# Attention kernel: two groups per slot, and PSUM banks shared anew between its stages

**Profile.** How to read it: one execution, slowest core, us unless ns; L and a number is a source line. 1 busy time by engine, 2 the same in 40 slices (tenths; PEclk the granted TensorE clock), 3 DMA queues, 4 the chain that set the end, 5 groups by cost and what they waited for, 6 DMA issues and landing times.

```text
span 423.3 us, 13499 instructions; the slowest of 8 cores (420.9 to 423.3 us)
## 1 busy us (share of the span) xinstructions
PE 411.4 (97%) x4828; PEld 363.4 (86%) x4828; DVE 359.7 (85%) x818; ACT 298.4 (70%) x1342; POOL 301.7 (71%) x581
## 2 busy tenths in 40 slices
PE   8899999999999999999999999999999999999985
PEld 7776889898998989899898989989898998877764
DVE  1888888988899898988889888998889988777776
ACT  4944766866786686777678667766867776678883
POOL 4913878778767877877787787687778776666672
PEclk9999999999999999999999999999999999999999
DMA  7426665766756676656656766665766545455672
GB/s 182 136 84 163 149 171 155 188 159 182 189 150 167 169 190 181 169 150 174 179 159 192 182 169 174 163 157 166 196 178 167 157 101 134 129 149 151 166 179 98
DMA packets 104948, 68.26 MB, mean 161 GB/s; under 512 B 71857, under 2 KB 88498, under 8 KB 104882
## 3 DMA queue, kind: packets, MB, share of 16 engines
q1 hardware_dynamic: 104882, 67.40, 60.6%
HBM read 17.04 MB, written 16.78 MB: 80 GB/s over the span
## 4 chain that ended last, share of the span: by engine, by line
PE 86%; POOL 4%; ACT 3%; DVE 3%; DMA 2%; issue 1%; SPq 0%; DVEq 0%
PE s_banks L558 15%; PE o_bank L594 15%; PE t_banks L572 12%; PE qk_bank L533 10%; PE qk_bank L534 7%; PE qk_bank L535 6%; PE vru_banks L544 6%; PE vru_banks L545 6%; PE vru_banks L546 6%; ACT attn L329 2%; POOL x_lo L262 2%; DMA x_in<-x 2%; POOL attn L273 1%; DVE neg_max L407 1%; DVE qk L378 1%
## 5 line engine op out<-in xcount | busy, mean ns | idle before, releaser
L273 POOL TENSOR_SCALAR attn<-attn,row_inv,unary 128x128 f32<-128x128 f32 x504 | 219.0, 451 | 99.6 <-DVE row_inv L413 99.6
L329 ACT ACTIVATE attn<-s_banks,neg_max 128x128 f32<-128x128 f32 x472 | 165.8, 377 | 95.6 <-DVE neg_max L407 94.7
L329 ACT ACTIVATION_READ_ACCUMULATOR attn<-s_banks,neg_max 128x1 f32 x472 | 101.9, 216 | 0.0
L378 DVE TENSOR_TENSOR qk<-qk_bank,offset 128x512 f32<-128x512 f32 x128 | 88.3, 690 | 15.4 <-PE qk_bank L535 6.3
L407 DVE TENSOR_REDUCE neg_max<-s_banks 128x4 f32<-128x512 f32 x118 | 75.9, 684 | 21.7 <-PE s_banks L558 21.7
L262 POOL TENSOR_TENSOR x_lo<-x_in,x_hi 128x512 fp32r<-128x512 f32 x64 | 81.6, 1279 | 14.7 <-ACT x_hi L305 14.6
L394 DVE TENSOR_TENSOR vr<-vru_banks,bvru 128x512 f32<-128x512 f32 x120 | 81.2, 677 | 4.4 <-PE vru_banks L546 3.0
L594 PE MATMUL o_bank<-v,attn_t 128*64 128x64 f32 x2048 | 73.8, 225 | 1.1 <-ACT attn_t L323 0.7
L594 PEld LDWEIGHTS o_bank<-v,attn_t 128*64 128x64 f32 x2048 | 65.0, 138 | 9.1 <-issue 1.7
L544 PE MATMUL vru_banks<-wvru_hi,x_lo 128*128 128x258 f32 x240 | 68.9, 287 | 2.1 <-DVE u_logit L400 1.2
L323 ACT COPY attn_t<-t_banks 128x512 f32<-128x512 f32 x123 | 68.2, 632 | 2.3 <-PE t_banks L572 2.3
(11 more groups left out here) (65 smaller groups left out, 437.9 us busy)
## 6 DMA issues: line engine op xcount, KB each, us to landing
x_in<-x SPq DMA_DIRECT2D x64, 256.0 KB, 3.5
qk<-qk SPq DMA_DIRECT2D x128, 128.0 KB, 2.9
v<-vr SPq DMA_DIRECT2D x128, 128.0 KB, 3.1
out<-o_sb SPq DMA_DIRECT2D x64, 256.0 KB, 2.7
wvru<-w_vru SPq DMA_DIRECT2D x1, 129.0 KB, 2.1
wqk<-w_qk SPq DMA_DIRECT2D x1, 128.0 KB, 5.1
b_row<-b_vru SPq DMA_DIRECT2D x1, 1.0 KB
bqk<-b_qk SPq DMA_DIRECT2D x1, 2.0 KB, 4.9
```

What stands on the lines that cost most here:

```text
L273: last = nc.gpsimd.tensor_scalar(attn[:, c % ATTN_RING, g, b, :], attn[:, c % ATTN_RING, g, b, :], row_inv[:, c % ROW_RING, g, b:b + 1], u ...
L329: last = nc.scalar.activation(attn[:, c % ATTN_RING, g, b, :], score_banks(c)[:, g * BANK + b * N:g * BANK + (b + 1) * N], ACT.Exp, bias=n ...
L378: nc.vector.tensor_tensor(qk[:, s % QK_RING, which, :, 0:NH + 1:2, :].rearrange("p b g f -> p g b f"), qk_bank[:, :].rearrange("p (b g f) ...
```

**Old kernel.**

- time, median of 3 runs: 425.55 us (423.89 to 425.67)
- profiled execution, its time: 425.1 us
- its span, slowest core: 423.3 us
- TensorE busy: 411.4 us (97%)
- VectorE busy: 359.7 us (85%)
- ScalarE, GpSimd busy: 298.4 us (70%), 301.7 us (71%)
- granted TensorE clock: 1.00 in every stage
- TensorE from 60 to 360 us: 300.00 us busy of 300.00
- from the scores of one slot to those of the next: 6.09 us (201.68 to 207.77)
- chain that ended last: TensorE 86% of the span

**Computes.**

```python
# inputs 2048 x 128 x 128 (batch, features, embedding), float32; 2 heads of 64
unary = inputs @ unary_w.T + unary_b
unary_weight = softmax(unary, axis=1).reshape(bs * n_head, -1, 1)
query = (inputs @ wq_w.T + wq_b).reshape(bs * n_head, -1, dph)
key   = (inputs @ wk_w.T + wk_b).reshape(bs * n_head, -1, dph)
value = (inputs @ wv_w.T + wv_b).reshape(bs * n_head, -1, dph)
mu_query = query - query.mean(axis=1, keepdims=True)
mu_key   = key - key.mean(axis=1, keepdims=True)
pair_weight = softmax(einsum('bnd,bmd->bnm', mu_query, mu_key) / sqrt(dph), axis=2)
output = ((unary_weight + pair_weight) @ value).reshape(bs, -1, attn_dim)
output = output + inputs @ res_w.T + res_b
```

**Change tried.** From slot 0 to slot 55 the slots go by twos. TensorE does the scores of two groups, their two output products, then values and projections of two groups in turn, then the transposes of two groups. The other engines and the DMA queue get the same order by pairs. Scores of odd groups use s_banks and those of even groups t_banks; transposes of even groups use vru_banks and of odd groups t_banks; the first half of the values uses vru_banks and the second s_banks; outputs of even groups go through qk_bank and of odd groups through o_bank; the small steps of a span use o_bank. The last eight slots stay single, with other banks. The rings of the values are shifted by one.

```diff
+        SINGLE = GROUPS - SPAN
+        LATE = SINGLE - 3
         def value_banks(u, pair):
-            return s_banks if u < SPAN and pair == 1 else vru_banks
+            return s_banks if pair == 1 else vru_banks
         def score_banks(c):
-            return vru_banks if late(c) and c % 2 == 1 else s_banks
+            if c % 2 == 1:
+                return s_banks
+            return vru_banks if late(c) else t_banks
+        def turn_banks(d):
+            return vru_banks if d % 2 == 0 and not late(d) else t_banks
+        def output_bank(d):
+            return qk_bank if d % 2 == 0 and d < LATE - 2 else o_bank
...
 # DMA queue
+            for s in range(0, SINGLE, 2):
+                if s >= 2:
+                    token_values(s - 3)
+                for t in (s + SPAN + X_RING, s + SPAN + X_RING + 1):
+                    if exists(t):
+                        load_on(t)
...
+                    store(s - 5)
...
+                    store(s - 4)
+                cross(s)
+                cross(s + 1)
...
 # GpSimd
+            for s in range(0, SINGLE, 2):
...
+                    weights(s - 3)
...
+                    weights(s - 2)
+                for a in (s + SPAN + 2, s + SPAN + 3):
...
+                        low_part(a)
...
 # ScalarE
+            for s in range(0, SINGLE, 2):
+                for c in (s - 3, s - 2):
+                    if exists(c):
+                        exponentials(c, 0)
+                        exponentials(c, 1)
+                if s % SPAN == 0:
+                    token_exponentials(s)
+                for a in (s + SPAN + 2, s + SPAN + 3):
+                    if exists(a):
+                        split(a)
+                for t in (s - 3, s - 2):
+                    if exists(t):
+                        attn_t_copy(t, 0)
+                        attn_t_copy(t, 1)
...
 # VectorE
+            def token_maxima(s):
+                dve.wait_ge(u_turned, span(s))
+                nc.vector.tensor_reduce(u_neg_max[:, :], logits_turned(s),
+                                        AX.X, ALU.max, negate=True).then_inc(u_max_ready, 1)
...
+            for s in range(0, SINGLE, 2):
+                j, ca, cb, da, db, ua, ub = s % SPAN, s - 3, s - 2, s - 5, s - 4, s + SPAN, s + SPAN + 1
+                if exists(ca):
+                    maxima(ca)
+                if exists(cb):
+                    maxima(cb)
+                if exists(ca):
+                    inverse(ca, 0)
+                if exists(da):
+                    output(da)
+                if exists(db):
+                    output(db)
+                if exists(ca):
+                    inverse(ca, 1)
+                values(ua, 0)
+                wait(dve, offset_ready, span(s))
+                centre(s, QUERY)
+                if exists(cb):
+                    inverse(cb, 0)
+                values(ua, 1)
+                if j == 2:
+                    token_weights_copy(s)
+                centre(s, KEY)
+                if j == 0:
+                    token_maxima(s)
+                if j == SPAN - 2:
+                    offsets(s + 2, s)
+                if exists(cb):
+                    inverse(cb, 1)
+                values(ub, 0)
+                centre(s + 1, QUERY)
+                values(ub, 1)
+                if j == 0:
+                    token_weights(s)
+                centre(s + 1, KEY)
...
 # TensorE
             def weighted(d):
...
+                wait(pe, o_copied, d if d >= LATE - 1 else d - 1)
+                if output_bank(d) is qk_bank:
+                    pe.wait_ge(qk_copied, 2 * (d + 4))
...
+            for s in range(0, SINGLE, 2):
+                j, ua, ub = s % SPAN, s + SPAN, s + SPAN + 1
+                if exists(s - 3):
+                    scores(s - 3)
+                if exists(s - 2):
+                    scores(s - 2)
...
+                    weighted(s - 5)
+                if exists(s - 4):
+                    weighted(s - 4)
+                values(ua, 0)
+                wait(pe, o_copied, s - 3)
+                project(s, QUERY)
+                values(ua, 1)
+                if j == 2:
+                    turn_token_weights(s)
+                project(s, KEY)
+                if j == 0:
+                    pe.wait_ge(vru_copied, 2 * (s + SPAN))
+                    turn_logits(s)
+                if j == SPAN - 2:
+                    span_means(s, ub)
+                values(ub, 0)
+                project(s + 1, QUERY)
+                values(ub, 1)
+                project(s + 1, KEY)
+                if exists(s - 3):
+                    turn_attn(s - 3, 0)
+                    turn_attn(s - 3, 1)
+                if exists(s - 2):
+                    turn_attn(s - 2, 0)
+                    turn_attn(s - 2, 1)
```

More of the change, by code:

```diff
@@ L141, in attention_kernel, with span_bank, logits_turned, means @@
         unary_turned, unary_copied = sem("unary_turned"), sem("unary_copied")
[L143 to L146, removed]
+        def span_bank(s):
+            return o_bank if 0 <= s < SINGLE else t_banks[:, 0:BANK]
+        def logits_turned(s):
+            return span_bank(s)[0:SPAN_BS, 0:NH * F].rearrange("p (h n) -> p h n", h=NH)
+        def means(s):
+            return span_bank(s)[:, 0:2 * NH * SPAN_BS].rearrange("p (w n) -> p w n", w=2)
+        def weights_turned(s):
+            return span_bank(s)[:, 0:NH * SPAN_BS].rearrange("p (g b) -> p g b", g=NH)
         DMA = 16
@@ L226, in _ @@
                 load(t)
-            for s in range(FIRST, GROUPS + 5):
-                e, ahead = s - 5, s + SPAN + X_RING
-                if exists(s - 3) and s % 2 == 1:
+            for s in range(FIRST + 1, 0):
+                load_on(s + SPAN + X_RING)
+            for s in range(0, SINGLE, 2):
+                if s >= 2:
                     token_values(s - 3)
-                if exists(e):
-                    sp.wait_ge(o_copied, e + 1)
-                    sp.dma_start(out[e], o_sb[:, e % OUT_RING, :, :]).then_inc(out_stored[e % OUT_RING], DMA)
-                if exists(s):
[L238 to L248, removed]
+                for t in (s + SPAN + X_RING, s + SPAN + X_RING + 1):
+                    if exists(t):
+                        load_on(t)
+                if exists(s - 5):
+                    store(s - 5)
[3 more added lines that the diff above has]
+                cross(s + 1)
+            for s in range(SINGLE, GROUPS + 5):
+                if s % 2 == 0 and exists(s - 3):
+                    token_values(s - 3)
+                store(s - 5)
+                if exists(s):
+                    cross(s)
             for r in range(OUT_RING):
@@ L289, in constants @@
                 nc.gpsimd.tensor_scalar(b_centred[:, KEY:], b_centred[:, KEY:], 1.0 / NH, None, ALU.mult).then_inc(constants_ready, 1)
-            for s in range(FIRST, GROUPS + 3):
-                if exists(s + SPAN + 1):
-                    low_part(s + SPAN + 1)
+            for s in range(FIRST, 0):
+                low_part(s + SPAN + 1)
                 if s == FIRST + 3:
                     constants()
+            low_part(SPAN + 1)
+            for s in range(0, SINGLE, 2):
                 if exists(s - 3):
                     weights(s - 3)
+                if exists(s - 2):
[3 more added lines that the diff above has]
+                        low_part(a)
+            for c in range(LATE, GROUPS):
+                weights(c)
         @block.scalar
@@ L332, in exponentials, with token_exponentials, split @@
                 last.then_inc(exp_done, 1)
[L334 to L339, removed]
+            def token_exponentials(s):
+                act.wait_ge(u_max_ready, span(s))
+                for h in range(NH):
+                    nc.scalar.activation(u_exp[:, h, :], logits_turned(s)[:, h, :], ACT.Exp,
+                                         bias=u_neg_max[:, h:h + 1], scale=1.0,
+                                         accum_out=u_sum[:, h:h + 1]).then_inc(u_exp_done, 1)
+            def split(a):
+                high_part(a)
+                if on_scalar(a):
+                    sums(a)
+            for s in range(FIRST, 0):
+                split(s + SPAN + 1)
                 if s == FIRST + 2:
@@ L344, in _ @@
                     nc.scalar.copy(wqk_hi[:, :, :], wqk[:, :, :]).then_inc(wqk_hi_ready, 1)
[L345 to L356, removed]
+            split(SPAN + 1)
+            for s in range(0, SINGLE, 2):
[6 more added lines that the diff above has]
+                for a in (s + SPAN + 2, s + SPAN + 3):
+                    if exists(a):
+                        split(a)
[3 more added lines that the diff above has]
+                        attn_t_copy(t, 1)
+            for s in range(SINGLE, GROUPS):
+                if s % SPAN == 1:
+                    token_exponentials(s)
+                exponentials(s - 3, 0)
+                exponentials(s - 3, 1)
+                if s > SINGLE:
+                    attn_t_copy(s - 4, 0)
```

(178 more changed lines are left out.)

54 lines of the change are left out of this document (36 added, 18 removed).

**Outcome.** The edit cost 7.3% of the run time.

The changed kernel takes 456.2 us (median of 4 executions, 455.61 to 456.97) against 425.4 us before: 1.073 times as long, with a 95% interval from 1.071 to 1.075.

The account below looks back on a forecast made before the run. It took TensorE and VectorE's emptying of qk_bank between projections to bound each pair: 12.75 us, 0.57 over two slots, +16 us over 28 pairs, less about 3 us from small steps, on 425.4 us: 438 us, range 425 to 446.

Parts of the forecast that it names:

- the single bank, emptied between projections, sets the pace of a pair: Query and key projections: VectorE must empty qk_bank each time, so 1.75 us from projection to projection; first starts at about 5.1.
- A plain pair of 12.75 us, 0.57 more than before: Paired slots: 5.1 us to the first projection, three steps 5.25, last projection 0.8, transposes 1.6; +16 us over 28 pairs.
- the filling of the pipeline at the start stays as it is: Start of the kernel: filling was claimed to stay as before, with no time added.
- the small steps of a span give back 3 us: Means, logits and token weights of every span: claimed to fall partly into the waits, giving back about 3 us.
- grouping like matmuls saves more than seen, 0.65 us a pair: TensorE's pairs: 0.65 us less each if values and projections keep pace, about 409 us; faster by over 0.5% given 0.13.
- 1.2 too many at the end: Last eight slots: claimed to stay as they are, with no time gained or lost.

**Why the prediction was right in its direction and wrong in its size.**

The main cause, as the runs show it: query and key projections share one PSUM bank, and the change took away the transposes that TensorE used to do while VectorE emptied it. With only half of the values in between, projections start 1.75 us apart where TensorE needs 1.41. Giving the key projection a bank of its own in 7 of the 28 pairs shortened those pairs from 12.96 to 11.89 us (the first of them from 12.49 to 11.84) and the kernel from 456.2 to 449.0 us. A plain pair of the change is 0.78 us longer than two slots before, which makes 18.7 of the 30.3 us of span that were lost; the second cause is the filling at the start, 10.8 us, of which 9.6 went with the order of the transfers alone. By the same 1.07 us a pair, a second bank in all 28 pairs would be worth about 30 us (an estimate; no run did it for all pairs): the lost 0.78 a pair and 0.29 that doubled blocks save.

Point by point:

- **That the single bank, emptied between projections, sets the pace of a pair.** Right. The prediction had 1.75 us from projection to projection, and it was 1.81, 1.74 and 1.76. It had the first projection 5.1 us after the scores; measured 5.01. Moving only the transposes in the kernel before, without pairing, gave the same wait: 1.83 us from query to key projection and a slot of 6.59 us instead of 6.09, of which the wait is 0.3 us.
- **A plain pair of 12.75 us, 0.57 more than before.** The right terms, one mis-sized: it was 12.96. The transposes of two groups took 1.84 us and not 1.6. I had read 0.80 us from a slot where a projection follows them; with more transposes behind them they cost 0.87, and with scores behind them 0.97. Over 24 pairs the 0.21 us are 5 us.
- **That the filling of the pipeline at the start stays as it is, so put at nothing.** This is the step that failed most, by 8.5 us. By slot 8 the changed kernel was 10.8 us behind, 2.3 us of which the prediction had in its first four pairs. The prediction followed the order of TensorE and VectorE and did not follow the DMA queue, where in the first pair two loads of x, waiting for sums that are made last, stood ahead of the transfers that the first scores need. TensorE waited 7.0 us, and its granted clock was 0.50 until about 45 us. With the transfers of query and key halves ahead of the loads in the first pair the kernel took 451.4 us, and with the second pair's ahead of the value transfers as well 447.8 us, with the clock at 1.00 in every window from 30 to 60 us: 8.4 us in all for an order of issue. (Of the clock: 0.50 is the lower of its two levels, 1.2 GHz, and it was 1.00 from 32 to 35 us and 0.50 from 35 to 39 us, while TensorE stood idle from 32.15 to 39.19 us; with the waits at the start gone it stayed at 1.00. The page "TensorE: Matmul & The Clock Gate" of the Trainium skill, section "What's actually happening", names the same two levels and idleness as the reason, and the trace agrees.)
- **That the small steps of a span give back 3 us, falling into the waits.** Wrong in sign. The pairs with such steps took 13.08 and 14.06 us against 12.96 for a plain one, 1.2 us in most spans, where they cost 0.8 before (a span took 49.50 us, and eight plain slots 48.72). The long one has nothing to do with TensorE. VectorE's product for the token weights came to run beside GpSimd's low parts of x and took 2.39 us instead of 0.41, and the next maxima were late by 1.1 us. Done after them it took 0.41 us again in all spans but the first, and the kernel 449.7 us: 6.5 us for the place of one small instruction. The Trainium skill, page "SBUF — State Buffer", section "SBUF: two separate sides", says that a VectorE operation with two SBUF inputs and a GpSimd operation that reads SBUF take one shared port by an exclusive lock. The trace agrees: the product has two SBUF inputs and ended 0.28 us after GpSimd's two low parts (196.17 and 195.89 us), while a centring, which has one operand in PSUM, took its 0.69 us beside two low parts as well (at 220.97 us; low parts from 220.38 to 222.90).
- **That grouping like matmuls saves more than seen, 0.65 us a pair, as the way to the other side.** The saving is there but less than half as large, and the doubt was right. (28 times 0.65 us would give 407 us, and not the 409 stated.) Two groups of scores took 1.98 us instead of 2.20 and two outputs 2.02 instead of 2.16. The saving before the first projection was mostly lost at VectorE, which frees the bank at 5.0 us: TensorE had its values done at about 4.85 us. But where the bank was doubled the pair beat the two old slots, 11.89 against 12.18 us; so there the grouping was a gain of 0.3 us a pair, which the shared bank turned into a loss of 0.8.

The sum: +10.8 us at the start, +20.7 in the 24 pairs behind it (24 x 0.78 = 18.7 for plain pairs, and for the small steps 5 x 1.1 for the long pairs, 6 x 0.12 for the 13.08 us pairs and 0.4 more in one of them, less 6 x 0.78 that they cost before, which is 1.9), -1.2 at the end. The forecast had 13 of these 30.3 us: it was short by 8.5 at the start, by 5 in the size of the pairs and by 5 in the small steps, and had 1.2 too many at the end. With the transfers of the first pair reordered, a second bank in 7 pairs and the small product moved, all in one kernel, the time was 436.4 us; of what is left against 425.4, 3.8 us lie at the start and most of the rest in the pairs that still share the bank.

**What to carry to other kernels.**

When work is regrouped so that like stands by like, ask of every buffer that is reused inside the group what used to run while it was emptied; a single bank with a round trip of 1.75 us, 0.8 of it the projection itself, needs about 0.95 us of other work between its uses, and here had 0.7. Follow the queue of transfers through the first rounds as carefully as the engines, since a queue that issues in order holds urgent transfers behind loads that could wait (7.0 us here). And a busy share of 98% does not say that an engine sets the pace: in the plain pair TensorE was recorded busy for 12.67 of 12.96 us, and a second bank still took 1.07 us off.

**What the runs showed of the hardware that I had not expected.**

- An instruction of VectorE with two SBUF operands, 0.41 us alone, stood for up to 2.40 us while GpSimd worked through two low parts, though it began 0.4 us behind the start of the first and that one takes 1.28 us. In one span it got in between the two: begun at 246.84 us, again 0.42 us behind the first, it took 1.14 us, ended 0.28 us behind the end of that first low part, and the two GpSimd instructions took 2.70 us instead of 2.52. Why it got in there and not in the other spans is open.
- A transfer of query and key halves that was issued behind four value transfers and two loads landed after 6.85 us, against a median of 2.8 us.
- The first matmul of a projection holds the next one back for 0.34 us after a stop and for 0.24 us where it follows the values without one. So waits of 0.22 to 0.30 us cost 0.34 us a step on average. The stop is not the only thing that does this: behind outputs, with no stop recorded, it was 0.33 us in the kernel before (203.86 to 204.19).
